# Five row gathers in front of every five scatter-adds, in place of 125 and then 125

### What does this kernel compute?

```python
def _L1_gnn_ref(x, edge_index, W1, b1, W2, b2):
    src, dst = (edge_index[0], edge_index[1])
    xs, xd = (x[src], x[dst])
    def reflection(a, b):
        h = jax.nn.relu(jnp.concatenate([a, b], axis=1) @ W1.T + b1)
        return h @ W2.T + b2
    ...
    F_s = householder(reflection(xs, xd))
    F_d = householder(reflection(xd, xs))
    L_sd = -jnp.einsum('eki,ekj->eij', F_s, F_d)
    ...
    msg_s = coef[:, None] * jnp.einsum('eij,ej->ei', L_sd, xd)
    msg_d = coef[:, None] * jnp.einsum('eji,ej->ei', L_sd, xs)
    out = x - jnp.zeros_like(x).at[src].add(msg_s) - jnp.zeros_like(x).at[dst].add(msg_d)
    return jax.nn.relu(out)
```

### Which lines change?

GpSimd's program for chunk k is no longer 125 gathers and then 25 rounds of five scatter-adds of chunk k-2. It waits for the chunk's index load and for the row numbers of chunk k-2, and then runs 25 rounds, each of five gathers of chunk k followed by the waits and the five scatter-adds of chunk k-2. Chunks 0 and 1 still gather alone, and the last two scatters still run alone. The numbers of gathers and of scatter-adds and all other engines' programs stay.

```diff
-    def scatter_pool(self, g, o, k, b):
+    def scatter_pool(self, g, o, k, b, beside=None):
 
         g.wait_ge(o.s_ixs, k + 1)
+        g.sem_inc(o.s_pass, 1)
         rounds = o.cols // PER_SET
         assert rounds * PER_SET == o.cols and SETS == 2
         for q in range(rounds):
             s = (b * rounds + q) % SETS
-
+            if beside is not None:
+                beside(q)
             g.wait_ge(o.s_sv, k * o.sums + -(-(q + 1) * PER_SET // 4))
             g.sem_inc(o.s_pass, 1)
...
                         g.wait_ge(s_ix[b], (k - b) * 8 + 16)
                         g.sem_inc(s_pass, 1)
-                        for j in range(CH):
-                            g.indirect_dma_start(G[b][:, j, :], None, self.tab17, bass.IndirectOffsetOnAxis(
-                                ap=IX[b][:, j:j + 1], axis=0)).then_inc(s_g[b], 16)
-                        if not first(k, 2):
-                            self.scatter_pool(g, o, k - 2, b)
+
+                        def rows(a, n):
+                            for j in range(a, min(a + n, CH)):
+                                g.indirect_dma_start(G[b][:, j, :], None, self.tab17, bass.IndirectOffsetOnAxis(
+                                    ap=IX[b][:, j:j + 1], axis=0)).then_inc(s_g[b], 16)
+                        if first(k, 2):
+                            rows(0, CH)
+                        else:
+                            n = -(-CH * PER_SET // o.cols)
+                            self.scatter_pool(g, o, k - 2, b, beside=lambda q: rows(q * n, n))
```

### What did one profiled run look like?

How to read it: one execution, slowest core, us unless ns; L and a number is a source line. 1 busy time by engine, 2 the same in 40 slices (tenths; PEclk the granted TensorE clock), 3 DMA queues, 4 the chain that set the end, 5 groups by cost and what they waited for, 6 DMA issues and landing times. The chain is left out here.

```text
span 30696.8 us, 179472 instructions
## 1 busy us (share of the span) xinstructions
PE 9400.9 (31%) x51963; PEld 7911.4 (26%) x51963; DVE 9882.9 (32%) x15504; ACT 1836.8 (6%) x4735; POOL 23015.0 (75%) x19698
## 2 busy tenths in 40 slices
PE   0000001000001643444444444337666765200004
PEld 0000001000001533344333344336555654100003
DVE  1444442111111433333333333223433432333332
ACT  0000000000000100000000000001111111000000
POOL 5777775777776888888888888868888884577776
PEclk9999997555555555555555555568877876655556
DMA  2111110111111111111111111222222221566664
GB/s 74 33 28 33 33 28 20 29 29 27 27 28 14 14 8 11 11 11 11 11 11 9 11 11 11 8 35 14 12 14 14 12 12 32 169 205 205 205 205 133
DMA packets 2263178, 1387.68 MB, mean 45 GB/s; under 512 B 1145037, under 2 KB 2108962, under 8 KB 2245106
## 3 DMA queue, kind: packets, MB, share of 16 engines
q0 software_dynamic: 1331008, 603.76, 17.1%
q10 hardware_dynamic: 814800, 576.02, 6.0%
q1 hardware_dynamic: 116450, 196.97, 1.9%
HBM read 667.39 MB, written 707.96 MB: 45 GB/s over the span
## 5 line engine op out<-in xcount | busy, mean ns | idle before, releaser
L1080 POOL DMA_INDIRECT acc<-column_sums,sum_rows x5875 | 9755.2, 1660 | 1823.7 <-issue 1773.9
L669 POOL DMA_INDIRECT gathered<-gat_table,src_index x6250 | 6057.3, 969 | 2053.3 <-issue 2053.3
L1893 POOL DMA_INDIRECT gathered<-message_table,src_index x3125 | 3056.5, 978 | 987.3 <-issue 951.7
L1265 POOL DMA_INDIRECT gathered<-sheaf_table,src_index x3125 | 3011.7, 964 | 1028.1 <-issue 1027.1
L1021 PE MATMUL column_sum<-edge_values,equal_src 128*128 128x16 f32 x6250 | 1363.6, 358 | 4850.6 <-ACT column_sums L1059 3407.8
L1021 PEld LDWEIGHTS column_sum<-edge_values,equal_src 128*128 128x128 f32 x6250 | 1424.7, 332 | 4864.9 <-issue 3415.9
L517 PE MATMUL transposed<-ident,last_rows 128*128 128x128 f32 (+3 forms) x5 | 2.2, 441 | 8622.0 <-DVE sums L549 8622.0
L517 PEld LDWEIGHTS transposed<-ident,last_rows 128*128 128x128 f32 (+3 forms) x5 | 0.7, 148 | 8623.6 <-DVE sums L549 8623.6
L1034 DVE TENSOR_TENSOR equal_src<-src_row,src_chunk 128x512 f32<-128x512 f32 (+1 forms) x800 | 543.2, 679 | 4314.7 <-PE src_row L1005 4301.4
L717 DVE TENSOR_TENSOR scores<-alpha_dst,gathered 128x375 f32<-128x375 f32 (+1 forms) x50 | 34.8, 696 | 5637.7 <-DMA gathered<-gat_table,src_index 5637.7
L1005 PE MATMUL src_row<-ident,src_chunk 128*128 128x128 f32 x6250 | 1559.5, 429 | 0.0
(11 more groups left out here) (353 smaller groups left out, 18218.1 us busy)
## 6 DMA issues: line engine op xcount, KB each, us to landing
message_rows<-gathered ACTq DMA_DIRECT2D x250, 1600.0 KB, 10.5
gathered<-gat_table,src_index POOLq DMA_INDIRECT x6250
acc<-column_sums,sum_rows POOLq DMA_INDIRECT x5875, 3.1
gat_rows<-scanned ACTq DMA_DIRECT2D x25, 3375.0 KB
gat_rows<-scanned ACTq DMA_DIRECT2D x25, 2125.0 KB, 6.8
start_values<-starts SPq DMA_DIRECT2D x50, 1062.5 KB, 5.0
gathered<-sheaf_table,src_index POOLq DMA_INDIRECT x3125, 2.4
gathered<-message_table,src_index POOLq DMA_INDIRECT x3125, 2.9
```

Of the source, the lines that this page charges most:

```text
L669: g.indirect_dma_start(G[b][:, j, :], None, tab, bass.IndirectOffsetOnAxis(ap=IX[b][:, j:j + 1], axis=0)).then_inc(s_g[b], 16)
L1080: g.indirect_dma_start(self.acc[s * PER_SET + i], bass.IndirectOffsetOnAxis(ap=o.IXS[b][:, j:j + 1], axis=0), o.SV[b][:, j, :], None, comp ...
L1265: g.indirect_dma_start(G[b][:, j, :], None, self.tab17, bass.IndirectOffsetOnAxis(ap=IX[b][:, j:j + 1], axis=0)).then_inc(s_g[b], 16)
L1893: g.indirect_dma_start(G[b][:, j, :], None, self.qtab, bass.IndirectOffsetOnAxis(ap=IX[b][:, j:j + 1], axis=0)).then_inc(s_g[b], 16)
```

### What were the times without the change?

| what | value |
|---|---|
| time, median of 3 | 30697.53 us (30681.29 to 30699.2) |
| profiled execution | 30698.51 us, its span 30696.8 us |
| GpSimd (POOL) busy | 23015.0 us, 75% of the span |
| TensorE (PE) busy | 9400.9 us, 31% |
| VectorE (DVE) busy | 9882.9 us, 32% |
| ScalarE (ACT) busy | 1836.8 us, 6% |
| first gather of the sheaf stage | at 9672.8 us |
| last gather of the sheaf stage | at 19325.1 us |

### Did it help?

Change in run time: +0.52%.

The changed kernel took 30851.8 us (median, 30827.0 to 30884.01) against 30693.31 us for the kernel before on the same chip: ratio 1.0052, interval 1.0041 to 1.0063, so slower by 158.5 us. The profiled execution has a span of 30853.4 us against 30696.8, with the same granted TensorE clock, 0.665 of full speed. The following lines are of the page of the kernel after: GpSimd's busy time is up by 158 us, and no other engine's by more than 0.2 us.

A forecast was written before the change was run, and what follows sets the result against it. GpSimd's issuing was taken to bound the sheaf stage (10378 us). 30697.5 us plus 64 for the early wait and 90 for changing instruction kind gave 30850 us, 8 times in 10 between 30745 and 30960 us.

The forecast's parts named there:

- changes of kind: GpSimd switching between gathers and adds 50 times a chunk, not twice: 0.12 to 0.2 us a round, 70 to 115, taken as 90 us.
- Both named terms: The two costs in the forecast sum: +64 us for chunk 2's gathers waiting, +90 us for GpSimd changing its kind of instruction.
- The wait at the start: Sheaf stage, GpSimd: chunk 2's gathers, which started near 10018 us, must wait for chunk 0's row numbers at 10081.5 us: +64 us.
- The last chunks: End of the sheaf stage: the last chunk's compute of 247 us hides behind the 254 us scatter before it: +0 to 5 us.
- The steady state has no new wait: Mixed chunks: compute takes 247 us to row numbers, needed 415 us after the chunk's gathers end, so no wait is gained.
- a chunk costs 415 us either way: GpSimd, sheaf stage: a chunk's adds and gathers, 254 + 162 us, given as 415 us in both orders.
- The way to a faster kernel that did not come: Gathers sharing VectorE's compute shed 40% of the adds' 490 us loss: 30565 us; faster by over 0.2% had chance 0.1.

### Why was the prediction right in its outcome, and where its sum was off?

**The main cause.** The stage is bound by GpSimd's issuing of indirect DMAs, and the change adds work and a wait there while it removes no DMA. The added work is in the changes of kind: the first two instructions after GpSimd passes from gathers to scatter-adds, or back, are longer, 0.2 us together for each round of five gathers and five adds. The wait is that of chunk 2's gathers for chunk 0's row numbers, once at the start. In the trace, this wait of 71.1 us, 118 us for changes of kind over 575 rounds and 43 us of instructions held up longer beside VectorE's work, less 76 us of pauses that went away, make 157 of the 162 us by which the stage grew; the kernel grew by 158.5 us. Both named terms were tried by a run. With the wait alone, in the old order, the kernel took 68 us more than before. With the mixing but without that wait it took 94 us more. With the wait and mixed one by one it took 343 us more, and with the wait and mixed in runs of 25 only 27 us more. In the old order, in runs of 25, of five and of one, changes of kind make 5, 25, 123 and 239 us, and instructions held up make 575, 601, 618 and 695 us; so both grow with the number of changes, and no run tells the one from the other.

**The wait at the start.** The prediction had 64 us: chunk 0's row numbers are not there when chunk 2's gathers could start. The trace has 71.1 us. Most of the difference is that chunk 0's compute took 252 us from its first copy to its row numbers, against 247 us in the trace of before, and that the gather started 1.1 us behind them. That the wait would not be made up later was right.

**The last chunks.** Predicted was 0 to 5 us, since the last chunk's compute hides behind the scatter before it. The trace has no gap there, by a narrow margin: the row numbers of the last chunk were done at 19956.8 us, 18 us before its first add, at 19975.0 us.

**The steady state has no new wait.** This held. A chunk's compute of about 250 us fits into a mixed step. A chunk came around every 414.8 us before and every 419.0 us after (means from chunk 5 to chunk 24), and those 4.2 us are in the instructions and not in waits.

**Changes of kind: the step that was mis-sized.** The prediction took 90 us, from a bracket of 70 to 115 us; measured are 118 us. It counted one longer instruction of each kind, but the second after a change is longer too, 1.58 against 1.55 us for adds and 0.98 against 0.95 us for gathers. And it measured the first gather against the mean of all gathers, 0.964 us, which has the held-up ones in it, where a plain one takes 0.947 us.

**What was left out.** The prediction said that a chunk costs 415 us either way, but for the changes of kind. Two terms were missing, +43 us held up and -76 us of pauses. The two terms that it named came to 154 us and measured 189 us, 35 us more; the missing two make 32 us less. That 30850 us stands so near to the 30851.8 us measured is therefore luck in part: one error hid the other.

**The way to a faster kernel that did not come.** The prediction feared that gathers, in sharing VectorE's compute, would shed 40% of the adds' loss. The adds' part came as feared: what adds were held up by fell from 522 to 320 us, and their mean from 1723 to 1677 ns. But the gathers took up all of it and more, 299 us after against 54 before, since it is VectorE's instruction that sets the length of a hold, and not the DMA's kind. The timeline of both engines in the kernel after shows two holds:

```profile
14353.42 0.95 POOL L1269 DMA_INDIRECT gathered<-sheaf_table,src_index  x1 [0.30 <-issue]
14353.70 4.33 DVE L1377 TENSOR_TENSOR products<-vectors,src_dst 128x4000 f32<-128x4000 f32 x1
14354.67 4.17 POOL L1269 DMA_INDIRECT gathered<-sheaf_table,src_index  x1 [0.31 <-issue]
14358.06 4.32 DVE L1378 TENSOR_REDUCE dots<-products 128x250 f32<-128x4000 f32 x1
14359.15 0.95 POOL L1269 DMA_INDIRECT gathered<-sheaf_table,src_index  x1 [0.30 <-issue]
...
14362.87 4.33 DVE L1380 TENSOR_TENSOR products<-vectors,dots 128x4000 f32<-128x4000 f32 x1
14364.23 4.40 POOL L1082 DMA_INDIRECT acc<-column_sums,sum_rows  x1 [0.30 <-issue]
```

The gather that starts inside a multiply of 4.33 us with both inputs in SBUF ends 0.8 us after it; the one that starts inside a reduction of the same length takes its usual 0.95 us. A chunk has five such long two-input instructions, and each trace has 125 DMA instructions that were held up by them: 115 adds and 10 gathers before (377 + 31 = 408 us), 68 and 57 after (209 + 202 = 411 us), 51 and 74 when mixed one by one (163 + 255 = 418 us). These holds are the bulk of what is held up, and they hardly changed. The growth is beside VectorE's shorter instructions: 167 us before, 208 after, 277 when mixed one by one, of which 65, 78 and 134 us are beside its comparisons.

By the Trainium skill, SBUF — State Buffer, section "Who interferes with whom", a VectorE instruction with two SBUF inputs contends with a GpSimd instruction that reads SBUF, and a `tensor_reduce` on trn2 never does; this trace agrees in both, with 4.17 us and 0.95 us. The same section tells of a probe in which `tensor_tensor` did not stall DMA; here it held an indirect DMA's issue for 3.2 us, and the measurement decides. Also by the Trainium skill, Perfetto Trace Analysis, section "DMA Instruction — SWDGE (GPSIMD)", the time that the profile gives such a DMA on GpSimd is the making of its descriptors and not the move of its data; the trace agrees, with adds 1.55 us long whose data have landed 3.1 us after the issue (median).

### What carries over to other kernels?

Where one engine's issuing bounds a stage, reordering its instructions removes nothing; count what the new order adds: a wait that now stands in front of work which did not need it, once at the start of the pipeline, and a price for every change of kind. If two streams have to be interleaved on GpSimd, do it in long runs (25 gathers and 25 adds in turn cost 25 us of kind changes, 5 and 5 cost 123), and let the gathers of the first mixed step go ahead of the wait, which in runs of five gave 94 us over the kernel before and not 158. With runs of 25 a chunk took 413.4 us in the steady state, against 414.6 us in the old order on the same chip; runs of 25 with those gathers ahead of the wait were not run. A total that comes out right is to be checked term by term, as errors of opposite sign can hide in it.

### What did the runs show of the hardware?

- A pause of 3.1 to 4.0 us stood in front of the 114th gather of every one of the 25 chunks before, always that one, and was listed as "issue". Here is one of them, from the timeline of GpSimd in the kernel before:

```profile
14334.71 0.95 POOL L1265 DMA_INDIRECT gathered<-sheaf_table,src_index  x1 [3.26 <-issue]
```

It stayed with the wait alone (25 pauses, 81.3 us), and in the mixed kernels it is left only in chunks 0 and 1, which still gather 125 in a row, and in chunk 2 where that does too. Runs of 25 are free of it. It never stood in front of an add. Chunk 0, which has no adds before it, has it at the same place as the others. What makes it was not tried and stays open.

- After a change between indirect gather and indirect scatter-add, the first two instructions are longer: 1.63 and 1.58 us against 1.55 for adds, 1.02 and 0.98 us against 0.95 for gathers (medians of 575 in the kernel after). One by one, the first add is 1.59 us. Why it is so, no run here shows.

- Of the 129 DMA instructions that start inside one of VectorE's long two-input instructions in the kernel before, 125 end a fixed time behind it: 1.43 us for adds and 0.82 us for gathers (medians), which is 0.12 to 0.13 us less than each takes when nothing holds it up. The other four, gathers that start in its first 0.04 us, take their usual 0.95 us. Of those that lie wholly inside VectorE's reductions of 4.3 us, 81 before and 120 after, none was held up.
